# Prologue of a gated delta-rule layer: four banks for chunk 0's projections, chunk 1's spread among chunk 0's work

**Profiler page.** One profiled execution on the slowest core, in us unless ns is written; L12 is line 12 of the kernel. 1 busy time (PEld: TensorE's weight loads), 2 busy tenths in 40 slices (PEclk: granted clock), 3 DMA queues, 4 the chain that ended last, 5 costly groups with the idle time before them and its releaser, 6 DMA issues.

```text
span 1542.8 us, 48921 instructions
## 1 busy us (share of the span) xinstructions
PE 1285.4 (83%) x21312; PEld 956.7 (62%) x21312; DVE 968.0 (63%) x1797; ACT 681.3 (44%) x1000; POOL 1063.9 (69%) x1244
## 2 busy tenths in 40 slices
PE   1536548989998989989898999899998989898886
PEld 0413237676757667676757676776767576767575
DVE  6545464858685777767584857667675858683241
ACT  1322323545453636354444546364534455553331
POOL 4001857786978688887778687868877787878820
PEclk9657666989998999989797989899898999999897
DMA  7931122140405041413113050404141221412100
GB/s 191 67 68 31 30 45 70 34 91 19 108 9 116 8 94 31 96 32 88 37 40 86 13 114 6 103 22 95 32 93 32 50 77 36 91 33 66 32 7 6
DMA packets 195860, 88.72 MB, mean 58 GB/s; under 512 B 168256, under 2 KB 182848, under 8 KB 195392
## 3 DMA queue, kind: packets, MB, share of 16 engines
q1 hardware_dynamic: 195648, 85.60, 26.4%
HBM read 64.06 MB, written 21.50 MB: 55 GB/s over the span
## 4 chain that ended last, share of the span: by engine, by line
PE 54%; DVE 21%; issue 12%; ACT 4%; POOL 4%; DMA 3%; SPq 1%; DVEq 0%; ACTq 0%; POOLq 0%
PE pair L578 8%; PE conv_bank L570 7%; DVE cv L1167 7%; PE pair L648 6%; PE pair L753 5%; DVE decay L1206 5%; PE pair L698 3%; PE pair L745 3%; PE pair L715 3%; PE pair L671 3%; PE pair L635 3%; PE pair L734 2%; DVE o_out L1287 2%; PE pair L623 2%; POOL diagw L443 2%
## 5 line engine op out<-in xcount | busy, mean ns | idle before, releaser
L1167 DVE SCALAR_TENSOR_TENSOR cv<-conv_bank,conv_sb,cv 128x256 f32<-128x256 f32 x768 | 314.2, 474 | 164.3 <-ACT cv L909 164.3
L480 POOL TENSOR_TENSOR inverse<-inverse,outer 128x31 f32<-128x31 f32 (+15 forms) x496 | 322.5, 650 | 38.9
L478 POOL TENSOR_TENSOR outer<-blocks,inverse 128x31 f32<-128x31 f32 (+15 forms) x496 | 286.4, 577 | 76.7 <-DMA blocks<-blocks_scratch 43.7
L570 PE MATMUL conv_bank<-xc,w_qk_sb 128*128 128x268 f32 x512 | 170.1, 460 | 91.1 <-DVE cv L1167 84.8
L578 PE MATMUL pair<-w_v_sb,xc 128*64 128x512 f32 x1024 | 227.7, 598 | 0.0
L443 POOL TENSOR_TENSOR diagw<-scan_start,w_tok 128x1024 f32<-128x1024 f32 x32 | 60.9, 1902 | 215.6 <-DVE w_tok L1199 94.8
L570 PEld LDWEIGHTS conv_bank<-xc,w_qk_sb 128*128 128x128 f32 x512 | 96.6, 211 | 136.7 <-DVE cv L1167 110.9
L909 ACT ACTIVATE cv<-conv_bank,conv_sb 128x256 f32<-128x256 f32 x256 | 113.3, 476 | 106.2 <-PE conv_bank L570 69.0
L578 PEld LDWEIGHTS pair<-w_v_sb,xc 128*64 128x64 f32 x1024 | 71.0, 137 | 136.6 <-issue 134.9
L454 POOL TENSOR_TENSOR qk<-qk,cum 128x1024 f32<-128x1024 f32 x64 | 151.5, 2388 | 1.4 <-POOL inverse L480 0.3
L491 POOL TENSOR_TENSOR zo<-zo,zg 128x1024 f32<-128x1024 f32 x32 | 78.6, 2457 | 75.0 <-issue 48.8
(11 more groups left out here) (149 smaller groups left out, 2393.2 us busy)
## 6 DMA issues: line engine op xcount, KB each, us to landing
decay<-decay_scratch SPq DMA_DIRECT2D x64, 256.0 KB, 6.1
cum<-cum_scratch SPq DMA_DIRECT2D x64, 256.0 KB, 4.2
blocks<-blocks_scratch SPq DMA_DIRECT2D x16, 512.0 KB, 3.4
inverse_scratch<-inverse SPq DMA_DIRECT2D x16, 512.0 KB, 2.9
V<-inverse_scratch SPq DMA_DIRECT2D x64, 128.0 KB, 3.4
blocks_scratch<-Lt_lo SPq DMA_DIRECT2D x32, 128.0 KB, 2.9
blocks_scratch<-Lt_hi SPq DMA_DIRECT2D x32, 128.0 KB, 3.3
xc<-x_scratch SPq DMA_DIRECT2D x16, 134.0 KB, 2.7
```

The costliest lines, as they stand in the source:

```text
L478: link(tt(part, blocks[:, 0:r, r:r + 1].broadcast_to([LANES, r, w]), inverse[:, r:r + 1, r:BLK].broadcast_to([LANES, r, w]), ALU.mult), 2 * n)
L480: link(tt(inverse[:, 0:r, r:BLK], inverse[:, 0:r, r:BLK], part, ALU.subtract), 2 * n + 1)
L570: mm(bank_a[n % 2][:, 0:B * CW], w_qk_sb[:, 128 * n:128 * n + 128], xc[:, at.par, :, :].rearrange("p b t -> p (b t)"), start=True, stop=Tr ...
L1167: ins = stt(c4, bank_a[k][:, 0:B * CW].rearrange("p (b t) -> p b t", t=CW)[:, :, tap:tap + C], conv_sb[:, n, tap:tap + 1], c4, ALU.mult, A ...
```

**Starting point.**

- median of 3 executions: 1533.78 us (1532.55 to 1546.8)
- the profiled execution's own time: 1544.53 us
- its span in the trace: 1542.8 us
- PE busy: 83%
- POOL busy: 69%
- DVE busy: 63%
- ACT busy: 44%
- mean granted clock of TensorE: 0.889 of full speed

**Computes.**

```python
# x: (4, 1024, 128); H = 16 heads of HD = 64; x is layer-normed first
q, k, v, z = jnp.split(x @ W_in, 4, axis=-1)
b, a = jnp.split(x @ W_ba, 2, axis=-1)
qkv = causal_conv(concat([q, k, v]), conv_w)      # 4 taps for each channel
q, k, v = split(silu(qkv))                        # to (B, T, 16, 64)
beta = sigmoid(b); g = -exp(max(A_log, -2.3)) * softplus(a + dt_bias)
q = l2norm(q) * HD ** -0.5; k = l2norm(k)
def step(S, (qt, kt, vt, gt, bt)):
    S = S * exp(gt)
    S = S + outer(kt, (vt - kt @ S) * bt)
    return S, qt @ S
y = scan(step)
y = norm_w * y * rsqrt(mean(y * y) + 1e-6) * silu(z)
x = x + y @ W_o
x = x + ffn(layernorm(x))                         # three layers of +-1 weights, relu between
```

**Modification.** Chunk 0's odd pairs of projections go to the two halves of `pairs[0]`, under semaphores of their own, and its even ones stay in the two conv banks. The wait of ScalarE and VectorE for the scratch stores (which read `qk`) is dropped, but for ScalarE's first SiLU. Chunk 1's projections, first taps and SiLUs are moved among grams, values and gates of chunk 0. GpSimd scales q and k of the first half of chunk 0 before its substitution, and makes chunk 1's `diagw` after row 22 instead of after the last. `turn_inverse` of chunk 0 goes behind two sets of taps of chunk 2.

```diff
+        def conv_bank(at, m, k):
+            if isinstance(at.c, int) and at.c == 0:
+                if m % 2:
+                    return pairs[0][:, 512 * k:512 * k + 512], early_full[k], early_empty[k], m // 2
+                return bank_a[k][:, :], a_full[k], a_empty[k], m // 2
+            return bank_a[k][:, :], a_full[k], a_empty[k], at.c * 8 + m - 4
...
             diagonal(fixed(0), 0)
             diagonal(fixed(0), 1)
-            substitute(fixed(0), 0, BLK)
+            scale_qk(fixed(0), 0)
+            substitute(fixed(0), 0, 23)
             diagonal(fixed(1), 0)
             diagonal(fixed(1), 1)
+            substitute(fixed(0), 23, BLK)
...
@@ TensorE @@
             for m in range(8):
                 conv_pair(zero, m)
+            for k in range(2):
+                pe.wait_ge(early_empty[k], 4)
             keys_to_tokens(zero, 0)
             norm_sums(zero)
             keys_to_tokens(zero, 1)
             norms_to_tokens(zero)
-            for q in range(NQ):
-                gram(zero, q, 0)
-                gram(zero, q, 1)
-            pe.wait_ge(weights_done, TAPS)
+            conv_pair(one, 0)
+            gram(zero, 0, 0)
+            gram(zero, 0, 1)
+            gram(zero, 1, 0)
+            gram(zero, 1, 1)
+            conv_pair(one, 1)
+            pe.wait_ge(v_weights_done, TAPS)
             values(zero, 0)
+            conv_pair(one, 2)
+            conv_pair(one, 3)
             values(zero, 1)
+            conv_pair(one, 4)
             gates(zero, 0)
+            conv_pair(one, 5)
             gates(zero, 1)
-            for m in range(8):
-                conv_pair(one, m)
+            conv_pair(one, 6)
+            conv_pair(one, 7)
@@ ScalarE @@
-            act.wait_ge(scratch_out, 32)
...
             for g in range(4):
                 first_taps(zero, 2 * g)
                 first_taps(zero, 2 * g + 1)
+                if g == 0:
+                    act.wait_ge(scratch_out, 32)
                 silu(zero, g)
...
             key_norms(zero)
+            first_taps(one, 0)
+            first_taps(one, 1)
+            silu(one, 0)
             values(zero, 0)
+            first_taps(one, 2)
+            first_taps(one, 3)
+            silu(one, 1)
             values(zero, 1)
+            first_taps(one, 4)
             gates(zero, 0)
+            first_taps(one, 5)
             gates(zero, 1)
-            for g in range(4):
-                first_taps(one, 2 * g)
-                first_taps(one, 2 * g + 1)
-                silu(one, g)
+            silu(one, 2)
+            first_taps(one, 6)
+            first_taps(one, 7)
+            silu(one, 3)
@@ VectorE @@
-            dve.wait_ge(scratch_out, 32)
...
             weigh(zero)
-            for q in range(NQ):
-                cumulate(zero, q)
-            for q in range(NQ):
-                products(zero, q, 0)
-                products(zero, q, 1)
-            for m in range(8):
+            conv(one, 0)
+            cumulate(zero, 0)
+            products(zero, 0, 0)
+            products(zero, 0, 1)
+            cumulate(zero, 1)
+            products(zero, 1, 0)
+            products(zero, 1, 1)
+            for m in range(1, 8):
                 conv(one, m)
...
-
-            turn_inverse(zero)
             conv(fixed(2), 0)
             conv(fixed(2), 1)
+            turn_inverse(zero)
```

More of the change, by code:

```diff
@@ L194, in build @@
         a_empty = [sem(f"conv_empty{n}") for n in range(2)]
+        early_full = [sem(f"early_full{n}") for n in range(2)]
+        early_empty = [sem(f"early_empty{n}") for n in range(2)]
         def pair(name, at):
@@ L210, in build @@
         xst_out, gate_dve, gate_act, cum_chain, scratch_out = [sem(n) for n in ("xst_out", "gate_dve", "gate_act", "cum_chain", "scratch_out")]
-        weights_done = sem("weights_done")
+        weights_done, v_weights_done = sem("weights_done"), sem("v_weights_done")
         settle_pe, settle_pool, settle_dve, settle_sp = [sem(f"settle_{n}") for n in ("pe", "pool", "dve", "sp")]
@@ L437, in _ @@
             for j in range(TAPS):
-                tt(w_v_sb[:, j, :], w_v_sb[:, j, :], w_v_raw, ALU.mult).then_inc(weights_done, 1)
+                tt(w_v_sb[:, j, :], w_v_sb[:, j, :], w_v_raw, ALU.mult).then_inc(v_weights_done, 1)
             def diagonal(at, q):
@@ L502, in chunk @@
                 for q in range(NQ):
-                    scale_qk(at, q)
+                    if q > 0 or not (isinstance(at.c, int) and at.c == 0):
+                        scale_qk(at, q)
                     scale_v(at, q)
@@ L567, in conv_pair @@
                 for n in tiles(m):
[L568 to L571, removed]
+                    bank, bank_full, bank_empty, used = conv_bank(at, m, n % 2)
+                    if not (isinstance(used, int) and used == 0):
+                        pe.wait_ge(bank_empty, used)
+                    mm(bank[:, 0:B * CW], w_qk_sb[:, 128 * n:128 * n + 128], xc[:, at.par, :, :].rearrange("p b t -> p (b t)"),
+                       start=True, stop=True).then_inc(bank_full, 1)
             def values(at, q):
@@ L787, in _ @@
                 gram(one, q, 1)
-            pe.wait_ge(weights_done, TAPS + 6)
+            pe.wait_ge(weights_done, 6)
             conv_pair(fixed(2), 0)
@@ L903, in first_taps @@
                 for n in tiles(m):
-                    act.wait_ge(a_full[n % 2], at.c * 8 + m + 1)
+                    bank, bank_full, _, used = conv_bank(at, m, n % 2)
+                    act.wait_ge(bank_full, used + 1)
                     if n % 2 == 0 and g < 2 and not (isinstance(at.c, int) and at.c == 0):
@@ L908, in first_taps @@
                         act.wait_ge(silu_done, at.c * 4 + g - 1)
-                    go(cv[:, n % 8, :].rearrange("p (b t) -> p b t", t=C), bank_a[n % 2][:, 0:B * CW].rearrange("p (b t) -> p b t", t=CW)[:, :, 0:C],
+                    go(cv[:, n % 8, :].rearrange("p (b t) -> p b t", t=C), bank[:, 0:B * CW].rearrange("p (b t) -> p b t", t=CW)[:, :, 0:C],
                        ACT.Copy, scale=conv_sb[:, n, 0:1]).then_inc(tap0_done, 1)
             def silu(at, g):
-                for a in range(2):
-                    act.wait_ge(a_empty[a], at.c * 8 + 2 * g + 2)
+                for m in (2 * g, 2 * g + 1):
+                    for k in range(2):
+                        _, _, bank_empty, used = conv_bank(at, m, k)
+                        act.wait_ge(bank_empty, used + 1)
                 if not (isinstance(at.c, int) and at.c < 2):
@@ L1015, in _ @@
             key_norms(one)
-            act.wait_ge(weights_done, TAPS + 6)
+            act.wait_ge(weights_done, 6)
             first_taps(fixed(2), 0)
@@ L1166, in conv @@
                         c4 = cv[:, n % 8, :].rearrange("p (b t) -> p b t", t=C)
-                        ins = stt(c4, bank_a[k][:, 0:B * CW].rearrange("p (b t) -> p b t", t=CW)[:, :, tap:tap + C], conv_sb[:, n, tap:tap + 1],
+                        bank, _, bank_empty, _ = conv_bank(at, m, k)
+                        ins = stt(c4, bank[:, 0:B * CW].rearrange("p (b t) -> p b t", t=CW)[:, :, tap:tap + C], conv_sb[:, n, tap:tap + 1],
                                   c4, ALU.mult, ALU.add)
-                        ins.then_inc(a_empty[k] if tap == TAPS - 1 else conv_step, 1)
+                        ins.then_inc(bank_empty if tap == TAPS - 1 else conv_step, 1)
             def squares(at, g):
```

**After the run.** Run time went down by 2.5%.

The changed kernel takes 1501.49 us (median of 4, 1497.64 to 1508.38) against 1536.03 us (median of 4, 1532.55 to 1546.8) before: 34.5 us less, a ratio of 0.975 with a 95% interval of 0.9705 to 0.9795. (The forecast stood on the first three executions of the kernel before, whose median was 1533.78 us; against that it is 32.3 us less.) The span of its profiled execution is 1496.7 us at a mean granted clock of 0.91.

The account below looks back on a forecast made before the run. The prediction took the prologue to be bound by rounds through TensorE, ScalarE and VectorE, one engine rarely limiting. Chunk 1's weights come 29 us earlier, 16 from interleaving; 28 survive an unchanged loop: 1534 - 28 = 1506 us, between 1497 and 1517.

Parts of the forecast that it names:

- Chunk 0: said 13 us: In the prologue, earlier taps and four banks end chunk 0's last SiLU near 112 us instead of 125: 13 us.
- the pace of a group: In chunk 0's projections, four banks hide the matmuls: VectorE's 2.44 us sets the pace, about 1.8 us of ScalarE between groups.
- Interleaving: said 16 us: Chunk 1's rounds spread over 35 us of gram, values and gates; 16 of the 29 us gained at its weights.
- The weights of chunk 1: GpSimd's weights for chunk 1, at the prologue's end, were to come near 177 us, 29 us earlier.
- should have come back in time: Chunk 0's substitution stops at row 23; its remaining rows, about 8 us, should return by the loop's need for the inverse.
- keeps GpSimd from becoming the bound: One scaling of q and k, pulled into GpSimd's prologue wait for the blocks, keeps GpSimd from becoming the bound; no size given.
- 28 us should survive: The loop is unchanged, so 28 us of the prologue's gain should remain in the time: 1534 - 28 = 1506 us.
- The feared other side: Loop at a lower granted clock, 3.5 us more per chunk over 16 chunks: 1562 us; slower by over 1%: 0.02.

**Why the prediction was right, and where its steps were off.**

The forecast was 28 us less, ending at 1506 us with a range of 1497 to 1517 us; the kernel takes 1501.49 us, 34.5 us less. The main cause is as forecast: VectorE's taps of chunk 0 no longer wait in rounds through two banks and for the stores, and chunk 1's taps no longer wait for the whole block of gram, values and gates. In the two traces, the first matmul of the loop starts at 203.9 us instead of 233.0, 29.1 us earlier. With the four banks and the early taps of chunk 0 alone this mark comes 17.3 us earlier (counted from the start of VectorE's long scan, the running sum of the gates, as all marks here). With chunk 1's interleaving and GpSimd's new order, but chunk 0's projections as before, it comes 13.4 us earlier. The sum, 30.7, is what both together bring (30.3).

- **Chunk 0: said 13 us, measured 16.** The last SiLU ends 36.6 us after the start of the long scan instead of 52.4. A round is the way of one pair of projections through TensorE, ScalarE and VectorE, and a SiLU follows each group of two. The mis-sized term is the pace of a group: two times 2.44 us of VectorE and 1.8 us of ScalarE, 6.7 us. In the trace it is 6.36 us (96.58 to 102.94 from SiLU to SiLU), which makes 1.0 us over three groups. The other 1.8 us or so stand in no term that the prediction prints. The first SiLU starts as soon as the store has landed (90.22 against 90.19 us), because ScalarE's table load of 1.28 us runs at 87.24 us, inside the wait for the store; in the kernel before it stood right ahead of the first SiLU (96.61 us). With the waits for the stores put back, the loop starts 6.3 us later; with two banks put back, 8.5 us later. The Trainium skill, in "ScalarE: Activation LUTs", What ACT_TABLE_LOAD costs, gives 1283 ns for the load; the trace's 1.28 us agrees.
- **Interleaving: said 16 us, measured 13.4.** The weights of chunk 1 were forecast near 177 us and came at 176.7, because this error and the one above cancelled, which is luck. One term was missing: VectorE collides with GpSimd. GpSimd's scaling of q and k, moved ahead, runs from 125.2 us for 6.65 us, and meanwhile VectorE's second scan takes 3.86 us for 2.28 and the small copy behind it 3.04 us for 0.17. Without that early scaling the loop starts 2.8 us earlier. The other was the clock: the two sets of values take 8.14 + 8.67 us where they took 15.07 us together before. Five of the six traces with interleaving have 16.0 to 17.0 us for them and one has 14.2; the two traces with the sets in one block have 15.07 and 14.61.
- **The cut substitution: "should have come back in time" failed.** GpSimd now stops the substitution of chunk 0 at row 23 for chunk 1's weights and does the rest behind them, and the forecast was that the inverse would still be back when the loop needs it. The nine remaining rows took 10.8 us (183.33 to 194.16), not 8. In the kernel before they took 9.0 us (182.92 to 191.91), so the forecast read 1 us too little; the rest is one product that took 2.45 us instead of 0.59 beside VectorE's scan. With the trip through DRAM the inverse was there at 202.5 us, after VectorE had been idle for 3.65 us. That no lead was lost by it has a cause that the forecast did not name. With the scaling no longer right behind the second weights' product, VectorE's second scan of chunk 1 and its copy take 2.55 and 0.38 us, where they took 4.34 and 2.13 us, so that the way from chunk 1's weights to the loop is 27.2 us long and was 27.0. The cut pays: with GpSimd's order and the place of the transpose put back together, the weights of chunk 1 wait 7.6 us for GpSimd, and the loop starts 3.3 us later (5.6 us later at VectorE's second transpose of an inverse, of which there is one a chunk). Of two kernels that both lack the early scaling, the one with the cut and the later transpose starts its loop 6.1 us earlier, though its values ran at the lower clock.
- **Early scaling: "keeps GpSimd from becoming the bound" failed.** GpSimd scales the first q and k of chunk 0 in its wait for the blocks. Without that the loop starts 2.8 us earlier, and the kernel takes 1503.4 us, a ratio of 0.9731 to before with an interval of 0.9662 to 0.98, not to be told from 0.975. With it and without it the loop's start waits for the inverse alike (VectorE idle for 3.65 and 4.05 us). What the scaling saves in the loop, 4.65 us of GpSimd when nothing collides, is not seen in the time.
- **"28 us should survive": they did, and more is seen.** The lead is 32.1 us at the third transpose of the inverse and 32.0 at the sixth. Between the start of the loop and the second transpose it grows by 1.5 us, at the same granted clock (0.83), and no cause is shown. In the chunk behind it the granted clock was 0.96 where it was 0.92 before, and it took 82.1 us instead of 83.5. The lead of these two traces goes on to 44.9 us, mostly in chunks where the kernel before had the lower granted clock (0.89 against 0.98 in a chunk of 87.4 against 82.2 us). The medians differ by 34.5 us, with executions of one kernel 11 to 14 us apart, so the 2 us or so beyond 32 are within that scatter. Executions at like clock say the same: four of the kernel before at a mean granted clock of 0.907 to 0.912 span 1534.4 us on average, three of the changed one at 0.908 to 0.911 span 1502.1 us, some 32 us less. The feared other side, a lower clock through the whole loop, did not come.

**What to carry to other kernels.**

- Where a round goes through several engines and each is idle for much of it, count the buffers before the work: two more banks turned a pace of 4.4 us into one of about 3.2, of which the busiest engine works 2.4. Then look for independent work to lay between the rounds that remain.
- When two parts of a change lie in series on one chain, their gains add; check that with a mark in the trace (here the first matmul of the loop). It tells apart parts of a few us where the times scatter by 11 to 14; the clock alone moved it by some 2 us.
- Work that is moved into another engine's idle time is not free if a neighbour uses the same memory at that moment: look at what lasts longer beside it.

**What the runs showed of the hardware.**

- **GpSimd and VectorE hold each other up.** A scan of 128 x 1024 on VectorE takes 2.28 us alone and 3.48 to 4.34 us beside GpSimd's product of the same size; a copy of 16 columns behind it took 2.13 to 3.04 us instead of 0.17. It works both ways: GpSimd's two scalings take 6.65 us beside these and 4.65 us alone. In the kernel before, the same collision stood at chunk 1. VectorE's timeline of the kernel before:

```profile
208.37 2.29 DVE L1206 TENSOR_TENSOR_SCAN decay<-decay,diagw 128x1024 f32<-128x1024 f32 x1 [2.14 <-POOL diagw L443]
...
212.80 4.34 DVE L1206 TENSOR_TENSOR_SCAN decay<-decay,diagw 128x1024 f32<-128x1024 f32 x1 [1.94 <-POOL diagw L443]
217.18 2.13 DVE L1208 COPY gam_last<-decay 128x16 f32<-128x16 f32 x1
```

  and GpSimd's in the changed kernel, scaling early and in the loop:

```profile
125.22 6.65 POOL L464 TENSOR_TENSOR qk<-qk,cum 128x1024 f32<-128x1024 f32 x2
...
196.09 4.65 POOL L464 TENSOR_TENSOR qk<-qk,cum 128x1024 f32<-128x1024 f32 x2
```

  The Trainium skill, "SBUF — State Buffer", Who interferes with whom, says that VectorE with two inputs in SBUF and a reading GpSimd take turns on a shared port, for a whole instruction at a time. That would make the second scan wait for what is left of a product of about 2.3 us (half of 4.65), which began 0.14 us ahead of it in the kernel before (212.66 us) and 0.64 us ahead in the changed one. By this estimate 2.2 and 1.7 us are left. The traces agree roughly: 4.34 - 2.29 = 2.05 us and 3.86 - 2.28 = 1.58 us. The copy reads one input only and is held too; why is not shown.
- **The same prologue does not get the same clock each time.** The values of chunk 0 took 7.09 us a set at a granted clock of 0.97 and 8.20 and 8.38 us at 0.82, in two kernels with the same order of work up to there (the first with all of GpSimd's order put back, the second without the early scaling). Both clocks are averages over a stretch between the levels of 1.2 and 2.4 GHz. What TensorE did ahead of it was alike in both: in the 30 us before, it was busy for 16.8 and 17.5 us at a granted clock of 0.73. What decided is not shown.
